# Border rows of a stencil product gathered by small transfers, and its operand kept in gelu's buffer

### What is the reference?

```python
# x: (32, 256, 256), bias fside: (32, 16, 256, 256)
x = x + (softmax(q @ k.T / 4 + bias, masked) @ v) @ Wo + bo
f = x + gelu2((ln(x) * g2 + beta2) @ W1 + b1) @ W2 + b2
df = -(grad(A[0] * f, rows) + grad(A[1] * f, columns)) + 0.5 * (
    grad2(B[0] * f, rows) + grad2(B[1] * f, columns) + two mixed grads of B[2] * f)
out = maximum(f + df * dt, 0)
```

### Which lines change?

The stencil matrices are nonzero off their two diagonal blocks only in one element each way (row 127 to row 128's output, and back). The eight matmuls with off-diagonal blocks are replaced by one matmul of 128x512: a tile `halo` holds, in eight partitions, the neighbouring row (high and low, of `u1` and `u2`) for each output tile, all other partitions zero, and `halo_w` holds the matching coefficients. Four transfers per item copy the rows from the split halves of `u` into `halo`, issued by SP after GpSimd has made the low halves (`s_ulo`); TensorE waits for them (`s_halo`). In SP's order they stand between the load of bias group 2 and, one slot later, the mask's load and the load of bias group 3.

The halves of `u1` and `u2` now lie in `g_hl`, gelu's buffer: `hT` no longer waits for the stencil, and ScalarE's first write of gelu does instead. The stencil moves from PE's slot 14 to 19, and other slots move by 0 to 6.

```diff
-AT_SP = {"src": 23, "mask": 7, "scatter": [10, 31], "bias": [11, 24, 6, 7], "store": 20}
-AT_POOL = {"power1": 0, "mask": 18, "power2": 15, "x2b": 28, "one_plus_tanh": [20, 24, 26, 27],
-           "g low": [25, 27, 30, 30], "u low": 12, "products": 11, "u1": 12, "u2": 5, "sides": 18, "side_sum": 18,
+AT_SP = {"halo": 6, "src": 23, "mask": 7, "scatter": [10, 31], "bias": [11, 24, 6, 7], "store": 21}
+AT_POOL = {"power1": 3, "mask": 16, "power2": 13, "x2b": 26, "one_plus_tanh": [20, 20, 26, 27],
+           "g low": [25, 27, 30, 30], "u low": 12, "products": 10, "u1": 11, "u2": 11, "sides": 13, "side_sum": 18,
            "centre_sum": 20}
-AT_PE = {"x.T": 13, "qk": [18, 28], "v": 8, "rec.T": 3, "rec spread": 6, "wo": 11, "h.T": 16,
-         "ffn1": [18, 19, 22, 26], "ffn2": [28, 33, 33, 35], "stencil": 14}
-AT_ACT = {"x.T": 12, "qk": [15, 28], "rec.T": 0, "rec spread": 5, "h.T": 13, "x": 1, "h": 13,
-          "tanh": [17, 19, 22, 25], "gelu high": [20, 22, 25, 28], "relu": 25}
-AT_DVE = {"norm1": 1, "x split": 13, "qk split": [19, 30], "v": 7, "rec": 0, "context": 6, "x2": 12, "h split": 15,
-          "gelu": [21, 23, 24, 26], "u high": 10, "edges": 5, "edge sums": 8, "z": 25, "x3": 35}
+AT_PE = {"x.T": 10, "qk": [18, 28], "v": 8, "rec.T": 5, "rec spread": 7, "wo": 12, "h.T": 17,
+         "ffn1": [18, 19, 22, 26], "ffn2": [28, 34, 35, 36], "stencil": 19}
+AT_ACT = {"x.T": 12, "qk": [15, 28], "rec.T": 3, "rec spread": 4, "h.T": 13, "x": 3, "h": 13,
+          "tanh": [18, 19, 22, 25], "gelu high": [20, 22, 25, 28], "relu": 25}
+AT_DVE = {"norm1": 0, "x split": 13, "qk split": [19, 30], "v": 8, "rec": 3, "context": 6, "x2": 12, "h split": 16,
+          "gelu": [21, 23, 24, 26], "u high": 11, "edges": 3, "edge sums": 8, "z": 25, "x3": 35}
...
-        u2_hl = sb("u2_hl", [P, 2, NT, D], F32R)
-        u1_hl = hT
+        halo = sb("halo", [P, NT, D], F32R)
+        halo_w = sb("halo_w", [P, P], F32R)
+        halo_raw = th[:, 0, 1, 0:P]
+        u1_hl, u2_hl = g_hl[:, :, 0:NT], g_hl[:, :, NT:2 * NT]
...
+                sp.wait_ge(s_halo0, 2)
+                for m in range(2):
+                    sp.dma_start(halo_raw[2 * m:2 * m + 2], stencils[m, P, 0:P].partition_broadcast(2)).then_inc(ld_halo, 16)
+                    sp.dma_start(halo_raw[4 + 2 * m:6 + 2 * m], stencils[m, P - 1, P:S].partition_broadcast(2))\
+                      .then_inc(ld_halo, 16)
 
...
+                    if sten and h == AT_SP["halo"]:
+                        sp.wait_ge(s_ulo, (i - 1) * 2)
+                        sp.wait_ge(s_st, i - 2)
+                        for m, u in enumerate((u1_hl, u2_hl)):
+                            for t, row in ((0, 0), (1, P - 1)):
+                                sp.dma_start(halo[4 * t + 2 * m:4 * t + 2 * m + 2, t, :].bitcast(F32),
+                                             u[row:row + 1, :, 1 - t, :].bitcast(F32))\
+                                  .then_inc(s_halo, 16)
...
+                pool.memset(halo[:].bitcast(F32), 0.0).then_inc(s_halo0, 1)
+                pool.memset(halo_raw, 0.0).then_inc(s_halo0, 1)
...
                     if sten and h == AT_PE["stencil"]:
                         pe.wait_ge(s_ulo, (i - 1) * 2)
                         pe.wait_ge(s_x3, i - 1)
+                        pe.wait_ge(s_halo, (i - 1) * 16 * 4)
+                        mm(M2[:], halo_w[:], halo[:], start=True, stop=False)
                         for t in range(NT):
                             for m, u in enumerate((u1_hl, u2_hl)):
-                                for k in range(NT):
-                                    for a in (0, 1):
-                                        last = mm(M2[:, t, :], sten_w[:, m, k, t * P:(t + 1) * P], u[:, a, k, :],
-                                                  start=(m == k == a == 0), stop=(m == k == a == 1))
+                                for a in (0, 1):
+                                    last = mm(M2[:, t, :], sten_w[:, m, t, t * P:(t + 1) * P], u[:, a, t, :],
+                                              start=False, stop=(t == m == a == 1))
...
                     if post and h == AT_ACT["h.T"]:
                         act.wait_ge(s_hT, i)
-                        if sten:
-                            act.wait_ge(s_st, i - 1)
                         act.activation(hT[:, 0], M0[:], ACT.Copy).then_inc(s_hhi, 1)
...
+                            if f == 0 and sten:
+                                act.wait_ge(s_st, i - 1)
                             act.activation(g_hl[:, 0, 2 * f:2 * f + 2], th[:, f % 2], ACT.Copy).then_inc(s_ghi, 1)
...
+                if h == 29:
+                    dve.wait_ge(ld_halo, 16 * 4)
+                    link(dve.tensor_copy(halo_w[:], halo_raw))
 
```

More of the change, by code:

```diff
@@ L199, in build @@
         s_pad = sem("s_pad"); s_mneg = sem("s_mneg")
+        s_halo0 = sem("s_halo0"); ld_halo = sem("ld_halo"); s_halo = sem("s_halo")
         s_u2h = sem("s_u2h"); s_u2l = sem("s_u2l"); s_u1l = sem("s_u1l")
@@ L243, in build @@
         b2_30, pR_30, pL_30, pC_30 = (Pb[:, k] for k in range(4))
-        u1hl_30, u2hl_31, u1hl_31 = xT[:, 0], xT[:, 1], hT
+        u1hl_30, u2hl_30, u2hl_31, u1hl_31 = xT[:, 0], wq_hl, xT[:, 1], hT
         x3_31 = x2b
@@ L788, in tail @@
                 for t in range(NT):
-                    for m, u in enumerate((u1hl_30, u2_hl)):
+                    for m, u in enumerate((u1hl_30, u2hl_30)):
                         for k in range(NT):
@@ L1336, in tail @@
                 dve.tensor_copy(u1hl_30[:, 0], u1[:]).then_inc(s_uhi, 1)
-                dve.tensor_copy(u2_hl[:, 0], u2[:]).then_inc(s_uhi, 1)
+                dve.tensor_copy(u2hl_30[:, 0], u2[:]).then_inc(s_uhi, 1)
                 dve.wait_ge(s_uhi, (d + 1) * 2)
-                for u, hl in ((u1, u1hl_30), (u2, u2_hl)):
+                for u, hl in ((u1, u1hl_30), (u2, u2hl_30)):
                     dve.tensor_tensor(hl[:, 1], u[:], hl[:, 0].bitcast(F32), ALU.subtract).then_inc(s_ulo, 1)
```

### What did one profiled run look like?

One profiled execution on the slowest core, in us unless ns is written; L12 is line 12 of the kernel. 1 busy time (PEld: TensorE's weight loads), 2 busy tenths in 40 slices (PEclk: granted clock), 3 DMA queues, 4 the chain that ended last, 5 costly groups with the idle time before them and its releaser, 6 DMA issues.

```text
span 1385.8 us, 34682 instructions
## 1 busy us (share of the span) xinstructions
PE 1315.1 (95%) x11184; PEld 1165.7 (84%) x11184; DVE 1089.7 (79%) x3799; ACT 1087.3 (78%) x3250; POOL 856.8 (62%) x981
## 2 busy tenths in 40 slices
PE   3879999999999999999999999999999999999986
PEld 3768888888888888888888888888888888888875
DVE  5578778888877778887888887788888778888758
ACT  2768888877888877888887788888778888778863
POOL 1206667666666766666776666676666667666653
PEclk8889999999999999999999999999999999999997
DMA  7765554465555456555446565545656554555510
GB/s 189 185 150 160 166 161 141 142 167 150 185 153 166 139 144 169 157 176 151 145 140 167 151 182 154 169 131 153 168 153 186 151 157 128 164 165 163 164 51 16
DMA packets 231108, 211.69 MB, mean 153 GB/s; under 512 B 29552, under 2 KB 230416, under 8 KB 230928
## 3 DMA queue, kind: packets, MB, share of 16 engines
q1 hardware_dynamic: 230448, 209.08, 52.9%
q10 hardware_dynamic: 480, 0.39, 0.2%
HBM read 150.68 MB, written 8.39 MB: 115 GB/s over the span
## 4 chain that ended last, share of the span: by engine, by line
PE 38%; DVE 22%; POOL 17%; issue 12%; ACT 9%; DMA 1%; ACTq 0%; SPq 0%; POOLq 0%; DVEq 0%
PE M L523 20%; POOL g_hl L453 8%; PE pT L566 6%; DVE bias L1165 6%; PE pS L554 3%; POOL x2b L446 3%; PE pS L556 3%; ACT Pb L898 3%; POOL th L450 3%; PE pCtx L584 2%; DVE qk L1040 2%; ACT th L939 2%; POOL rs L402 2%; DVE th L1227 2%; ACT xn L817 2%
## 5 line engine op out<-in xcount | busy, mean ns | idle before, releaser
L898 ACT ACTIVATE Pb<-bias,nmax 128x256 f32<-128x256 f32 x1024 | 510.8, 503 | 116.6 <-DVE nmax L1165 116.0
L1165 DVE CUSTOM_DVE_ANT_0 bias<-pS,bias 128x256 f32<-128x256 f32 x1024 | 389.7, 418 | 84.4 <-PE pS L556 76.8
L566 PE MATMUL pT<-ident,Pb 128*128 128x128 f32 x2048 | 309.9, 274 | 8.7 <-ACT PT L870 4.0
L556 PE MATMUL pS<-Ks,Qs 128*128 128x256 f32 x1024 | 304.1, 379 | 0.0
L566 PEld LDWEIGHTS pT<-ident,Pb 128*128 128x128 f32 x2048 | 237.4, 141 | 11.3 <-ACT Pb L898 6.1
L556 PEld LDWEIGHTS pS<-Ks,Qs 128*128 128x128 f32 x1024 | 198.8, 194 | 17.5
L554 PE MATMUL pS<-mneg,ident_b 128*128 128x512 bf16 x512 | 197.9, 387 | 9.8 <-DMA Ks<-qk 7.8
L870 ACT ACTIVATE PT<-pT 128x512 f32<-128x512 f32 x352 | 205.5, 584 | 0.0
L523 PE MATMUL M<-w_hl,g_hl 128*128 128x256 f32 x1488 | 195.5, 283 | 10.4 <-POOL g_hl L453 10.4
L523 PE MATMUL M<-hT,w_hl 128*128 128x256 f32 x1512 | 201.5, 283 | 2.5 <-DVE hT L1330 1.9
L898 ACT ACTIVATION_READ_ACCUMULATOR Pb<-bias,nmax 128x1 f32 x1024 | 196.2, 192 | 0.0
(11 more groups left out here) (222 smaller groups left out, 2362.6 us busy)
## 6 DMA issues: line engine op xcount, KB each, us to landing
bias<-fside SPq DMA_DIRECT2D x256, 512.0 KB, 4.9
Qs<-qk SPq DMA_DIRECT2D x381, 64.0 KB, 2.8
Ks<-qk SPq DMA_DIRECT2D x381, 64.0 KB, 2.8
src<-x SPq DMA_DIRECT2D x32, 256.0 KB, 5.4
out<-u SPq DMA_DIRECT2D x31, 256.0 KB, 5.2
mask_w<-mask SPq DMA_DIRECT2D x32, 64.0 KB, 4.6
PT<-W SPq DMA_DIRECT2D x1, 1024.0 KB, 8.9
grids<-B_grid SPq DMA_DIRECT2D x3, 256.0 KB, 5.8
```

What stands on the lines that cost most here:

```text
L556: last = mm(pS[n % 2][:, t, :], Qs[:, hd // 2, t * P:(t + 1) * P], Ks[:, hd, :], start=False, stop=(t == NT - 1))
L566: last = nc.tensor.transpose(pT[n % 2][:, k, t * P:(t + 1) * P], Pb[:, n % P_RING, t, k * P:(k + 1) * P], ident[:])
L898: act.activation(Pb[:, n % P_RING, t], bias[:, n // GROUP % 2, n % GROUP, t], ACT.Exp, scale=-1.0, bias=nmax[:, n, t:t + 1], accum_out=sum ...
L1165: dve.tensor_tensor_reduce(out=bias[:, n // GROUP % 2, n % GROUP, t], in0=pS[n % 2][:, t], in1=bias[:, n // GROUP % 2, n % GROUP, t], scal ...
```

### What were the times without the change?

| | before |
|---|---|
| time, median of 3 runs | 1388.26 us |
| the profiled execution | 1387.62 us, span 1385.8 us |
| busy: PE / PE weight loads | 1315.1 us (95%) / 1165.7 us (84%) |
| busy: VectorE / ScalarE / GpSimd | 1089.7 us (79%) / 1087.3 us (78%) / 856.8 us (62%) |
| mean granted TensorE clock | 0.984 of full speed |
| chain that ended last, by engine | PE 38%, DVE 22%, POOL 17%, issue 12%, ACT 9%, DMA 1% |

### What did the forecast say?

The prediction took TensorE's own work as close to the bound: 0.74 us saved in each of 30 passes, 22 us, less a third to a half lost, leaves about 13 us, so 1375 us, range 1363 to 1391 us.

### What happened to the run time?

Slower: a run takes 5.6% more time than it did.

The changed kernel took 1464.08 us (median of 4 runs, 1460.29 to 1468.19), beside 1388.2 us (median of 4) for the kernel before on the same chip: the ratio is 1.0557, with a 95% interval of 1.0537 to 1.0576. It is slower by 75.9 us, where 13 us less were forecast.

What follows compares the result with a forecast made beforehand.

Steps and rivals of the forecast that it cites:

- TensorE is nearly dense, so work taken from it mostly shows: Whole steady pass of 40.8 us: TensorE's longest wait is 0.34 us, so its own work is close to the bound.
- The size of the saving: Stencil on TensorE: eight matmuls go, 0.98 us, one of about 0.24 us comes; 0.74 us less a pass, 22 us over 30.
- The halo arrives in time: Stencil's new slot in the FFN's first product: halo lands about 672 us, some 2 us earlier, so TensorE should not wait.
- The late mask holds GpSimd 1 to 2 us, and TensorE with it: SP's mask load goes out near 669 us, lands about 674 us; GpSimd's first 1+tanh slips 1 to 2 us, FFN's third group waits.
- the discount: A third to a half of the 22 us gain taken as lost to the late mask and new slots; about 13 us remain.
- the strongest way to the other side: Late mask holds GpSimd 2 us every pass, 1 us reaching TensorE beyond the 0.74 us saved: 1397 us; chance of slower 0.18.
- The new slots: Moved places in the engines' order: claimed to take part of the gain, sharing the third to a half lost with the late mask.

### Why was the prediction wrong?

**The main cause.** The changed kernel took 1464.1 us against 1388.2 us because the change of slots left TensorE idle in two places of every pass and let its clock fall behind one of them. Next to none of it comes from the halo's transfers: with the sixteen matmuls at the new place and no transfer at all, the kernel took 1461.4 us, with the same two waits. The stencil matmuls had stood in front of the second layer norm's transposes, in a wait that does not show in the trace of before because they filled it. With them moved five slots later, TensorE waited there 1.87 us a pass in place of 0.24 us. The four edge products (VectorE operations of 128x8 on the grid's edge), moved two slots ahead and so in front of score reductions whose results TensorE needs, added a wait of 1.26 us. Together, net of the matmuls saved, 1.78 us in each of 30 passes, 53 us; and in 15 passes TensorE then ran at a granted clock near half for some 3 us, 1.53 us each, 23 us. With the eight remaining stencil matmuls, those of the diagonal blocks, put back in the old place and the edge products back in theirs, and the halo with its transfers kept, the kernel took 1389.2 us, beside 1386.8 us for the kernel before on the same chip.

**"TensorE is nearly dense, so work taken from it mostly shows."** This step failed. Matmuls followed one another almost without a gap in the trace of before, but part of them stood where the engine would have had to wait anyway, for the chain of output projection, VectorE's statistics, GpSimd's power and ScalarE's normalisation. Leaving eight of the sixteen stencil matmuls out of the kernel before, and nothing else, gave 1386.3 us, a ratio of 0.9993 (0.9982 to 1.0004): the wait behind them grew from 0.24 us to 1.15 us, and the pass stayed at 40.8 us. The mark of it was in the trace before: a wait for the normalised tile in every pass, 0.24 us, soon behind the stencil. The Trainium skill, in "Perfetto Trace Analysis", section "Identifying the Most-Contended Engine", warns that the busy share of matmuls is no good measure of how close TensorE is to its limit, and names the share of peak rate reached and the busy share of weight loads instead. The profile's page of the kernel before agrees as far as it goes, with 95% for matmuls beside 84% for weight loads; the runs add that even a stretch without gaps may be filling a wait.

**The size of the saving.** The forecast was 0.74 us a pass, as eight matmuls of 0.12 us go and one of about 0.24 us comes; the stencil went from 1.95 us to 1.15 us, 0.80 us. At the new place, where TensorE was not waiting, most of it showed: with the sixteen matmuls there and no halo, a pass at full clock took 43.22 us, against the changed kernel's 42.57 us, a difference of 0.65 us. The estimate of the work was right; that its removal shows at the old place was wrong.

**"The halo arrives in time."** The border rows, copied by four transfers, were to be in place before TensorE reaches the matmul that reads them. Right. In the pass that was read, the four transfers were issued from 704.57 to 707.09 us, the halo's matmul ran at 715.05 us, and TensorE had no idle time ahead of it; nor does it wait for the halo in any pass from 200 to 1200 us.

**"The late mask holds GpSimd 1 to 2 us, and TensorE with it."** The mask's load, which stands behind the transfers in SP's order, was to come so late that GpSimd and then TensorE wait. This, the step behind the discount and the strongest way to the other side, did not happen. The load did go out late, but GpSimd used the mask with no idle time ahead, since its other work now stood first, and the median from issue to landing was 2.0 us in place of 4.6 us. With the stencil and the halo as changed but all other slots as before, the mask did hold GpSimd, 2.5 us a pass, and TensorE waited for nothing that came of it.

**What was not priced.** "The new slots" shared with the late mask a discount of about 9 us in all and got no sum of their own; this term, mis-sized by far, is where the 76 us lie. The slot of the edge products is worth 0.8 us a pass: put back alone, it gave 1432.6 us. The stencil's place is worth more: with its diagonal part put back alone, 1409.6 us; with all slots as before except the stencil's, 1441.5 us. And no drop of the clock was thought of. The one way to a slower kernel that was argued, to 1397 us, went by the late mask alone, and the range closed at 1391 us.

### What carries over to other kernels?

Ahead of pricing work that is removed from, or moved off, the densest engine, ask what that engine would wait for at that place without it: a short wait right behind the work, in every pass, is a sign that the work may be filling a longer one. Here it was, and taking the work away gave nothing while putting it elsewhere cost in full. A small instruction costs its place in the queue: what stands behind it matters more than its size. Where a change opens a gap of about two microseconds on TensorE in every pass, price the clock too: here gaps of 1.87 us and more cost it in some passes, and the gaps of 1.26 us and less that were left without them cost it in none.

### What did the runs show of the hardware that was not expected?

- An idle time of 1.87 us was followed, in 15 passes, by some 3 us at a granted clock near half (0.53 from 708.4 to 712 us); the 12 matmuls of the query and key products, 1.41 us from their first start to the next group's in another pass, took 2.56 us. In the other passes of the same execution, behind the same 1.87 us, the clock stayed at 1.00. The 15 came in three runs of five passes each. With 2.27 us at that place (the edge products put back) it fell in 13 passes, with 2.19 us (all slots but the stencil's put back) in 14, mostly every second one; in none with 0.79 us (the diagonal part put back, and 1.26 us for `nmax` still there earlier in the pass), in none with 1.15 us (half of the stencil left out of the kernel before), and in none in the kernel before. The Trainium skill, "TensorE: Matmul & The Clock Gate", section "What's actually happening", says that the gate knows two states only, half and full rate; the matmuls here agree: most groups of six take 0.71 us or 1.28 us from start to start, and those between, such as 1.03 us, are rarer.
- The same two waits did not always cost the clock as often: with the sixteen matmuls at the new place and no halo, it fell in 2 passes of the profiled execution and not in 15, and the times were nearly equal, 1461.4 us and 1464.1 us. The mean granted clock of its four executions was 0.976 to 0.987, and 0.964 to 0.970 with the nine matmuls. Whether the seven matmuls more keep the clock up, and why a given pass falls, is left open; no run isolates it.
- Four products of 128x8 took 2.59 us on VectorE while GpSimd ran products of 128x512 beside them; single ones took between 152 and 1268 ns in the kernel after, with a median of 702 ns, and between 150 and 1257 ns, with a median of 468 ns, in the kernel before. The likely cause is the overlap with GpSimd's work, but no run took that work away, so it is argued and not shown.
